# Mixture of experts on one core: the experts' weights read in place, the steps written out

**Trace summary.** The page is one execution under the profiler, slowest core; times in us unless marked ns, Lnnn a source line. Parts: engine busy times, 40 slices in busy tenths (PEclk is TensorE's granted clock), DMA queues, the critical chain, the costliest instruction groups (busy, mean ns, idle before and its releaser), DMA issues.

```text
span 534.2 us, 9589 instructions
## 1 busy us (share of the span) xinstructions
PE 386.9 (72%) x2802; PEld 291.8 (55%) x2828; DVE 414.4 (78%) x602; ACT 330.4 (62%) x557; POOL 198.2 (37%) x313
## 2 busy tenths in 40 slices
PE   1687889779999772566677766777766769677774
PEld 1476779668888671234344444444444767454553
DVE  5799987557753675978788888888886466999995
ACT  4545443632222252888798889898888544877771
POOL 1746631322410024833233333232332600666660
PEclk9978999797999976987877789887886688999999
DMA  8620000000000085689999999899999200433322
GB/s 302 272 79 2 1 1 2 0 1 1 1 0 1 1 209 99 117 160 157 160 170 172 173 173 172 162 180 171 174 175 162 40 0 28 140 135 120 130 82 80
DMA packets 146553, 56.19 MB, mean 105 GB/s; under 512 B 134992, under 2 KB 143056, under 8 KB 145888
## 3 DMA queue, kind: packets, MB, share of 16 engines
q1 hardware_dynamic: 146528, 55.87, 47.6%
HBM read 21.19 MB, written 1.11 MB: 42 GB/s over the span
## 4 chain that ended last, share of the span: by engine, by line
PE 30%; DVE 24%; issue 20%; ACT 12%; DMA 10%; POOL 2%; DVEq 1%; ACTq 1%; SPq 0%; POOLq 0%
DMA pT<-pu 8%; PE psum L1227 6%; PE psum L1228 5%; PE psum L1229 5%; DVE smax L1072 5%; ACT pu L756 4%; PE psum L1395 4%; DVE pl L848 3%; PE psum L1247 3%; DVE prod L888 3%; DVE el L848 2%; ACT ph L630 2%; ACT sq L819 2%; DMA toki<-in_tok 2%; PE psum L1358 2%
## 5 line engine op out<-in xcount | busy, mean ns | idle before, releaser
L756 ACT ACTIVATE pu<-psum,smax,qsh 128x1024 uint16<-128x1024 f32 x128 | 153.4, 1205 | 20.3 <-POOL smax L361 11.8
L1072 DVE TENSOR_REDUCE smax<-psum 128x1 f32<-128x1024 f32 x128 | 153.2, 1216 | 16.2 <-PE psum L1395 15.1
L1395 PE MATMUL psum<-kT,qT 128*128 128x512 bf16 x230 | 90.0, 472 | 54.8 <-ACT pu L756 46.2
L1380 PEld LDWEIGHTS psum<-vint,pT 128*128 128x128 f16 x1024 | 54.3, 103 | 58.1 <-issue 20.9
L361 POOL TENSOR_SCALAR smax<-smax,nqsh 128x1 f32<-128x1 f32 x120 | 31.7, 265 | 125.6 <-DVE smax L1072 125.6
L622 POOL TENSOR_TENSOR hp<-hp,wb 128x512 f32<-128x512 f32 x32 | 46.8, 1483 | 51.9 <-DMA wb<-router_rows 32.8
L1380 PE MATMUL psum<-vint,pT 128*128 (+1 forms) x1024 | 55.7, 175 | 10.9 <-DMA pT<-pu 10.9
L1395 PEld LDWEIGHTS psum<-kT,qT 128*128 128x128 bf16 x256 | 17.1, 106 | 61.5 <-ACT pu L756 53.1
L848 DVE TENSOR_TENSOR pl<-prod,ph 128x512 fp32r<-128x512 f32 x32 | 39.1, 1221 | 15.1 <-ACT ph L630 15.1
L630 ACT ACTIVATE ph<-prod 128x512 fp32r<-128x512 f32 x32 | 20.2, 632 | 42.5 <-DVE prod L888 41.7
L888 DVE TENSOR_TENSOR prod<-gate_s,psum 128x512 f32<-128x512 f32 x34 | 23.1, 680 | 28.0 <-PE psum L1229 15.7
(11 more groups left out here) (216 smaller groups left out, 1036.0 us busy)
## 6 DMA issues: line engine op xcount, KB each, us to landing
wb<-router_rows SPq DMA_DIRECT2D x16, 512.0 KB, 3.7
cps<-in_cpw SPq DMA_DIRECT2D x3, 1024.0 KB, 12.1
X<-in_x SPq DMA_DIRECT2D x2, 512.0 KB, 4.2
craw<-in_ctx_t SPq DMA_DIRECT2D x1, 1024.0 KB, 7.7
tab<-in_table SPq DMA_DIRECT2D x1, 1024.0 KB, 10.1
side<-in_upper SPq DMA_DIRECT2D x1, 1024.0 KB, 14.2
e1raw<-in_rwg_t SPq DMA_DIRECT2D x2, 512.0 KB, 10.3
e1raw<-in_rw_t SPq DMA_DIRECT2D x2, 512.0 KB, 9.9
```

What stands on the lines that cost most here:

```text
L756: act.activation(part(pu, n, t), scores[slot(n, t)], ACT.Exp, bias=smax[t % 4][:, 1:2], scale=qsh[n % 3][:, t:t + 1], accum_out=zsum[n % 3 ...
L1072: dve.reduce_max(smax[t % 4][:, 0:1], scores[slot(n, t)], AX.X).then_inc(S["reduced"], 1)
L1380: mm = pe.matmul(mixed[:, t * HD:(t + 1) * HD], p[:, c * P:(c + 1) * P], vint[:, c, bass.ds(h * HD, HD)], start=c == 0, stop=c == NT - 1)
L1395: mm = pe.matmul(scores[slot(n, t)][:, b * HALF:(b + 1) * HALF], qT[n % 3][:, t * P:(t + 1) * P], kT[n % 3][:, b * HALF:(b + 1) * HALF], s ...
```

**Starting point.**

| | before |
|---|---|
| median of 3 runs | 535.58 us |
| profiled execution, its time / span | 535.94 / 534.2 us |
| mean granted TensorE clock | 0.881 |
| busy PE / DVE / ACT / POOL | 386.9 / 414.4 / 330.4 / 198.2 us |
| hp scaling on GpSimd, L622, first to last | 455.99 to 521.87 us |
| chain that ended last, shares by engine | PE 30%, DVE 24%, issue 20%, ACT 12%, DMA 10% |

**Computes.**

```python
shared = x2 @ sw1.T * sqrelu(x2 @ swg.T) @ sw2.T
xl = x2 @ Wdown.T                                # (1024, 64)
probas = sigmoid(x2 @ Wg.T)                      # (1024, 16)
_, idx = top_k(probas + biases, 8)
p = take_along_axis(probas, idx); p = p / p.sum(-1) * 2.5
w_dense[t, idx] += p                             # (1024, 16), zero where not chosen
for e in range(16):
    ye = xl @ rw1[e].T * sqrelu(xl @ rwg[e].T) @ rw2[e].T   # hidden 128
    acc = acc + w_dense[:, e:e + 1] * ye
out = shared + acc @ Wup.T
```

**Patch.** The copies into e1s and e2s, their buffers and their two semaphores are gone: the matmuls take their stationary operand from e1 and e2 directly, at the expert's index. The hardware loops of the stage, on every engine and for the transfers of wb, are written out, so that all indices and semaphore values are constants. The order of the remaining operations of each engine, the number of buffers and the lead of three steps stay.

```diff
@@ expert_halves: the order of the steps, for all engines
-        def expert_halves(eng, step):
...
-            for k in range(4):
-                step(k, k // 2, k, True)
-            with eng.Fori(1, NE // 2 - 2) as i:
-                for u in range(4):
-                    step(4 * i + u, 2 * i + u // 2, u, False)
-            for k in range(2 * NE - 8, 2 * NE):
-                step(k, k // 2, k % 4, False)
+        def expert_halves(step):
+
+            for k in range(2 * NE):
+                step(k, k // 2, k % 4)
@@ transfers of wb
-            spread(0, 0, True)
-            spread(1, 1, True)
-            with sp.Fori(1, NE // 2) as i:
-                spread(2 * i, 0, False)
-                spread(2 * i + 1, 1, False)
+            for e in range(NE):
+                if e >= 2:
...
+                    sp.wait_ge(S["scaled"], 2 * (e - 1))
+                sp.dma_start(wb[e % 2][:, :], wrow[e:e + 1, :].broadcast_to((P, T))).then_inc(S[f"wb_in{e % 2}"], 16)
@@ VectorE
-            def stage_in(e, n, first):
-                if not first:
...
-                    dve.wait_ge(S["filled"], MOE0 + 4 * (e - 1))
-                dve.tensor_copy(e1s[n][:, :, :], plain(e1[:, bass.ds(e, 1), :, :].rearrange("p o a b -> p (o a) b")))\
-                   .then_inc(S["stage_in"], 1)
...
-            def stage_out(e, n, first):
-                if not first:
...
-                    dve.wait_ge(S["expert_sum"], 2 * (e - 1))
-                dve.tensor_copy(e2s[n][:, :, :], plain(e2[:, bass.ds(e, 1), :, :].rearrange("p o a b -> p (o a) b")))\
-                   .then_inc(S["stage_out"], 1)
...
-            for n in range(2):
-                stage_in(n, n, True)
-                stage_out(n, n, True)
...
-            def expert_vector(k, e, u, first):
-                if u % 2 and within(k + 2) and not (first and u == 1):
-                    stage_out(e + 1, 1 - u // 2, False)
+            def expert_vector(k, e, u):
                 dve.wait_ge(S["expert_high"], k + 1)
-                if not first:
+                if k >= 4:
                     dve.wait_ge(S["expert_sum"], k - 3)
                 sub(el[u], hp[u], eh[u], "expert_low")
                 if within(k + LEAD):
-                    hidden(k + LEAD, (u + LEAD) % 4, first and u + LEAD < 4)
-                if u % 2 == 0 and within(k + 6):
-                    stage_in(e + 3, 1 - u // 2, False)
+                    hidden(k + LEAD, (u + LEAD) % 4)
@@ TensorE
-            def gates_ups(k, e, u, first):
-
-                if u % 2 == 0:
-                    pe.wait_ge(S["stage_in"], e + 1)
+            def gates_ups(k, e, u):
+
                 for m in range(2):
...
-                    pe.matmul(o, e1s[u // 2][:, m, :], half(xlh[:, :], u % 2), start=True, stop=False)
-                    pe.matmul(o, e1s[u // 2][:, m, :], half(xll[:, :], u % 2), start=False, stop=True).then_inc(S["filled"], 1)
+                    pe.matmul(o, e1[:, e, m, :], half(xlh[:, :], k % 2), start=True, stop=False)
+                    pe.matmul(o, e1[:, e, m, :], half(xll[:, :], k % 2), start=False, stop=True).then_inc(S["filled"], 1)
...
-                if u % 2 == 0:
-                    pe.wait_ge(S["stage_out"], e + 1)
                 pe.wait_ge(S["expert_low"], k + 1)
...
-                w = e2s[u // 2][:, :, :].rearrange("p a b -> p (a b)")
...
+                w = e2[:, e, :, :].rearrange("p a b -> p (a b)")
```

More of the change, by code:

```diff
@@ L274, in build @@
         e2raw = place("C", "e2raw", [P, NE, LAT], FP32)
-        e1s = [place("C", f"e1s{n}", [P, 2, HID], FP32R) for n in range(2)]
-        e2s = [place("C", f"e2s{n}", [P, 2, LAT], FP32R) for n in range(2)]
         at["D"] = base
@@ L308, in build @@
             "x_in0", "x_in1", "ident_in", "identb", "ctx_in", "tok_in", "cp_in0", "cp_in1", "cp_in2", "u_in", "tab_in", "side_in", "wkv_in", "wq_in", "moe_in",
-            "e1_in", "wrow_out", "wb_in0", "wb_in1", "stage_in", "stage_out", "out_done",
+            "e1_in", "wrow_out", "wb_in0", "wb_in1", "out_done",
             "zeroed", "filled", "drained", "vec_own", "act_own", "summed", "residual",
@@ L364, in build @@
         MOE_LOADS = 16 * 12
-        def expert_halves(eng, step):
-            for k in range(4):
-                step(k, k // 2, k, True)
-            with eng.Fori(1, NE // 2 - 2) as i:
-                for u in range(4):
-                    step(4 * i + u, 2 * i + u // 2, u, False)
-            for k in range(2 * NE - 8, 2 * NE):
-                step(k, k // 2, k % 4, False)
+        def expert_halves(step):
+            for k in range(2 * NE):
+                step(k, k // 2, k % 4)
         def within(k):
-            return not isinstance(k, int) or k < 2 * NE
+            return k < 2 * NE
         LEAD = 3
@@ L451, in _ @@
             sp.wait_ge(S["wrow_out"], 16)
-            def spread(e, n, first):
-                if not first:
+            for e in range(NE):
+                if e >= 2:
                     sp.wait_ge(S["scaled"], 2 * (e - 1))
-                sp.dma_start(wb[n][:, :], wrow[bass.ds(e, 1), :].broadcast_to((P, T))).then_inc(S[f"wb_in{n}"], 16)
-            spread(0, 0, True)
-            spread(1, 1, True)
-            with sp.Fori(1, NE // 2) as i:
-                spread(2 * i, 0, False)
-                spread(2 * i + 1, 1, False)
+                sp.dma_start(wb[e % 2][:, :], wrow[e:e + 1, :].broadcast_to((P, T))).then_inc(S[f"wb_in{e % 2}"], 16)
             for n in range(4):
@@ L615, in _, with scale @@
             pool.wait_ge(S["e1_low"], 4)
-            def scale(k, e, u, first):
-                if u % 2 == 0:
-                    pool.wait_ge(S[f"wb_in{u // 2}"], 8 * (e - u // 2) + 16)
+            def scale(k, e, u):
+                if k % 2 == 0:
+                    pool.wait_ge(S[f"wb_in{e % 2}"], 16 * (e // 2 + 1))
                 pool.wait_ge(S["drained"], drained(MOE0) + 2 * k + 1)
-                pool.tensor_tensor(hp[u], hp[u], half(wb[u // 2][:, :], u % 2), ALU.mult).then_inc(S["scaled"], 1)
-            expert_halves(pool, scale)
+                pool.tensor_tensor(hp[u], hp[u], half(wb[e % 2][:, :], k % 2), ALU.mult).then_inc(S["scaled"], 1)
+            expert_halves(scale)
         @block.scalar
@@ L807, in _, with rectify @@
                 copy(half(sh_h, q), prod[(32 + q) % NH][:, :], "high_ready")
-            def rectify(k, u, first):
+            def rectify(k, u):
                 act.wait_ge(S["filled"], MOE0 + 2 * k + 1)
-                if not first:
+                if k >= 4:
                     act.wait_ge(S["drained"], drained(MOE0) + 2 * (k - 4) + 1)
@@ L819, in square, with expert_scalar @@
                 act.activation(sq[u], sq[u], ACT.Square).then_inc(S["squared"], 1)
-            def expert_scalar(k, e, u, first):
-                v, fresh = (u + LEAD) % 4, first and u + LEAD < 4
+            def expert_scalar(k, e, u):
+                v = (u + LEAD) % 4
                 if within(k + LEAD):
-                    rectify(k + LEAD, v, fresh)
+                    rectify(k + LEAD, v)
                 act.wait_ge(S["scaled"], k + 1)
-                if not first:
+                if k >= 4:
                     act.wait_ge(S["expert_low"], k - 3)
@@ L834, in _ @@
             for k in range(LEAD):
-                rectify(k, k, True)
+                rectify(k, k)
                 square(k, k)
-            expert_halves(act, expert_scalar)
+            expert_halves(expert_scalar)
             for h in range(2):
@@ L1118, in _ @@
                 norm_lows(("norm", 3, q))
-            def stage_in(e, n, first):
-                if not first:
-                    dve.wait_ge(S["filled"], MOE0 + 4 * (e - 1))
-                dve.tensor_copy(e1s[n][:, :, :], plain(e1[:, bass.ds(e, 1), :, :].rearrange("p o a b -> p (o a) b")))\
-                   .then_inc(S["stage_in"], 1)
-            def stage_out(e, n, first):
-                if not first:
-                    dve.wait_ge(S["expert_sum"], 2 * (e - 1))
-                dve.tensor_copy(e2s[n][:, :, :], plain(e2[:, bass.ds(e, 1), :, :].rearrange("p o a b -> p (o a) b")))\
-                   .then_inc(S["stage_out"], 1)
-            dve.wait_ge(S["e1_low"], 4)
-            dve.wait_ge(S["moe_low"], 7)
-            for n in range(2):
-                stage_in(n, n, True)
-                stage_out(n, n, True)
             n = FIRST[("router", 0)]
@@ L1175, in _, with hidden @@
                 sub(half(sh_l, q), prod[j % NH][:, :], half(sh_h, q), "low_ready")
-            def hidden(k, u, first):
+            def hidden(k, u):
                 dve.wait_ge(S["squared"], 2 + k + 1)
                 dve.wait_ge(S["filled"], MOE0 + 2 * k + 2)
-                if not first:
+                if k >= 4:
                     dve.wait_ge(S["expert_high"], k - 3)
@@ L1193, in expert_vector @@
                 if within(k + LEAD):
-                    hidden(k + LEAD, (u + LEAD) % 4, first and u + LEAD < 4)
-                if u % 2 == 0 and within(k + 6):
```

(44 more changed lines are left out.)

**Forecast.** VectorE, with its casts, was taken to bound the mixture stage, then two chains at about 3.45 us per expert: 535.6 - 14 x (4.33 - 3.45) = 523.3 us. Predicted 523.5 us, range 519.5 to 528.5.

**After the run.** The kernel now needs 2.6% less time.

The changed kernel took 522.12 us (median of 4 runs, 520.21 to 523.24) against 536.08 us for the kernel before in the same comparison (533.34 to 536.98). The ratio is 0.9744, with a 95% interval of 0.9698 to 0.9791: 14.0 us less, faster.

A forecast was written before the change was run, and what follows sets the result against it.

The forecast's parts named there:

- The sum: Whole kernel: 535.6 us less 14 x (4.33 - 3.45) = 12.3 us from the mixture stage gives 523.3 us.
- 14 periods: Mixture stage, sixteen experts: about 14 expert periods are paced by the casts, each falling from 4.33 to 3.45 us.
- the tail after the last scaling: After the last expert: the forecast took this part to stay as it was.
- The next limit: Mixture stage without casts: not VectorE but two chains, 3.3 and 3.35 us per expert, taken as 3.45 with jitter.
- the refill of wb: Mixture stage: GpSimd's scalings 2.98 us plus 3.7 us to landing, 6.7 us for two experts, 3.35 us each.
- The forecast's other chain: Mixture stage: el, output matmuls, next gates, rectify, eh; without the cast, el two half-steps later starts after 3.3 us.
- 1.94 us of VectorE's time per expert: Mixture stage: the staging casts into e1s and e2s take this of VectorE's 4.33 us per expert.
- VectorE would need only 2.4 us: Mixture stage: with both casts removed, VectorE needs 2.4 us per expert and is no longer the limit.
- VectorE sets the pace: Mixture stage before the change: VectorE is busy for all of an 8 us stretch, one expert taking 4.33 us.
- TensorE's clock was to fall to the lower level: Mixture stage rival: 1.2 GHz level for half the stage, 5 us more, 541 us; slower by over 1% had chance 0.02.
- A refill of wb slowed to 4.5 us: Mixture stage, milder loss: denser traffic gives 3.75 us per expert and 527.5 us; no chance of its own given.

**Why the prediction was right.**

**The main cause.** The change is faster because VectorE's two staging casts per expert are gone from a stage where VectorE and GpSimd held each other up. With the casts put back alone the kernel took 535.55 us against 535.88 us of the kernel before (ratio 1.0017, interval 0.9986 to 1.0047: no difference). With the casts taken out and the hardware loops kept, at the price of using two experts' weights for all, it took 523.46 us; the full change takes 522.12 us. A gain from the written-out loops isn't shown; in the stage the traces differ by 0.9 us.

**The sum held.** The forecast was 523.5 us, from 14 periods x (4.33 - 3.45) = 12.3 us. From the first scaling to the end of the last the stage fell from 65.88 to 53.67 us, 12.2 us, and successive pairs of scalings come every 3.4 us. Another 1.2 us came from the tail after the last scaling, which the forecast left unchanged, and 0.4 us from ahead of the stage. The time of 522.12 us lies in the range of 519.5 to 528.5 us.

**The next limit was named rightly, but was not alone.** The forecast took the refill of wb as one of two chains: 3.0 us of scaling and 3.7 us of transfer for two experts. That is the chain that ended last in the changed kernel, 6.83 us a turn. But with a third buffer for wb the kernel took 523.22 us: GpSimd then never waits, and each scaling step takes 1.70 us, 3.41 us an expert. A limit of the same height lay behind the first, the turns that GpSimd and VectorE take. It didn't spoil the sum, since it comes to the same 3.4 us, but the forecast had no such term, and that is luck. The forecast's other chain (el, output matmuls, next gates, rectify, eh, at 3.3 us) was never tested alone. It can't be far off: in the changed kernel el starts 0.03 to 0.04 us after its eh is ready, and TensorE and ScalarE are busy for 7.71 and 7.65 us of 8.

**The step that failed is what the casts and VectorE's other work cost.** The forecast took 1.94 us of VectorE's time per expert as the casts' work, and said that VectorE would need only 2.4 us without them. By themselves they take 0.28 and 0.22 us; with the scaling on GpSimd cut to 8 columns, and all casts kept, they took 0.29 and 0.25 us and the expert 3.19 us instead of 4.33. The rest was waiting for GpSimd's scaling, recorded as busy time. Nor did VectorE come to 2.4 us: in the changed kernel it is busy for 7.50 us of 8, some 3.2 us of an expert's 3.4, since each el now takes 1.0 us instead of 0.68. By their own length the casts would have left VectorE at 2.4 + 0.5 = 2.9 us, under the next limit of 3.4, and couldn't have explained a period of 4.33 us. The forecast came out right because neither figure is a term of its sum: it set the measured period of 4.33 us, which holds the waiting, against 3.45 us from other engines' chains. That VectorE's new waits stay within 3.4 us was luck.

**How half a microsecond cost a whole one.** Before, GpSimd ran its two scalings in 2.98 us, then stood for 1.36 us until VectorE had done an el and an hp: 2.98 + 1.36 = 4.34 us, the old period. The forecast said that VectorE sets the pace; it was VectorE and GpSimd in turn. VectorE came late with that hp because the cast into e2s, issued at 486.23, ended only about when the pair of scalings did, at 484.47 + 2.98 = 487.45. With the cast into e1s alone put back, the el waited in its place, 1.77 us, GpSimd stood 1.29 us, and the kernel took 533.43 us. With both copies made by a one-element sum, which ran beside the scaling at 0.41 and 0.27 us, the stage of the traced run began at 3.5 to 3.6 us an expert and fell at 470 us into the same slow turn of 2.87 + 1.29 = 4.16 us. So a copy that doesn't wait for GpSimd can be there without the loss, and yet a part of the same run had most of it, with el doing the waiting. Which event moves a run from one pace to the other stays open.

The Trainium skill, "SBUF — State Buffer", section "Who interferes with whom", states that VectorE and GpSimd share a pair of ports, which is locked for a whole instruction: for VectorE's copies and casts in a mode with two ports, and for its operations with two inputs in SBUF against a GpSimd operation that reads SBUF. The traces agree: the cast of 0.22 us took up to 1.30, el with two SBUF inputs 0.68 to 1.8 us. The same section says that a VectorE operation with at most one SBUF input, outside those modes, doesn't contend, and that on trn2 a tensor_reduce never does; here hp, with one input in PSUM, stayed at 0.67 to 0.69 us in both kernels, and the sums stayed at 0.41 and 0.27 us beside the full scaling.

**The rivals.** TensorE's clock was to fall to the lower level for half of the stage, at 541 us. (That mean took 3.1 us an expert for the other half; with the forecast's own 3.45 us it is 4.8 us and about 542.) TensorE went from 5.77 to 7.71 us busy in 8 us and the granted clock stayed at 1.00. A refill of wb slowed to 4.5 us, at 527.5 us, didn't come either: the transfer lands after 3.6 us in the median, before it was 3.7.

**What to carry to other kernels.**

Where VectorE and GpSimd work side by side in SBUF, compare an instruction's duration in the stage with the same instruction where GpSimd is idle: here the excess was waiting, and it was passed on to all that stood behind it. A short copy can then cost more than its length, and its removal bring more; price it by the period between two like instructions, not by its own length. And when one buffer more takes the named wait away and brings no time, look at whether the engine behind it has become gapless: here GpSimd ran without a gap at 3.41 us an expert once the transfer's 3.4 us no longer held it.

**What the runs showed of the hardware that was not expected.**

- A VectorE cast of 128x128 fp32 numbers took 0.22 us with GpSimd idle and 1.30 us beside GpSimd's multiplication of 128x512; one of 128x256 took 0.28 and 0.79 us. All of it is booked as busy time, so VectorE read as full (8.00 us of 8) when its own work was about 2.9 of 4.33 us, an estimate: 4.33 less the casts' 1.94 in the stage, plus their own 0.5.
- A sum over an axis of one element copies the same tile in 0.41 us (128x256) and 0.27 us (128x128), with GpSimd busy or not: longer than an undisturbed cast, and shorter than a disturbed one.
- With the copies made by such sums, one trace holds two paces, 3.5 to 3.6 and 4.16 us an expert, with the change between them in the middle of the stage. The four runs of that kernel lie between 523.3 and 536.5 us; that the pace makes this spread isn't shown, as only one was traced.
